# An attention kernel on eight cores: rounds of two quarters, the block diagonal of K written by DMAs

### What does this kernel compute?

```python
def modulated_linear(x, s, aff_w, aff_b, w, b):
    style = s @ aff_w.T + aff_b
    w_mod = w[None, :, :] * style[:, None, :]
    demod = jax.lax.rsqrt(jnp.sum(w_mod * w_mod, axis=2) + EPS)
    w_mod = w_mod * demod[:, :, None]
    return jnp.einsum('bni,boi->bno', x, w_mod) + b
...
kx = modulated_linear(x, s, k_aff_w, k_aff_b, k_w, k_b).reshape(B, N, H, D)
q = k = v = kx                       # B, N, H, D = 32, 512, 16, 32
scores = jnp.einsum('bnhd,bnjd->bnhj', q, k) / math.sqrt(D)
A = jax.nn.softmax(scores, axis=-1)  # over the 16 heads of one token
out = jnp.einsum('bnhj,bnjd->bnhd', A, v).reshape(B, N, F)
out = x + modulated_linear(out, s, o_aff_w, o_aff_b, o_w, o_b)
```

### What was edited?

Quarters go in eight rounds of two. TensorE does scores of both, attention of the two before, the transposes of both, and then two projections. The block diagonal of K is written, for rounds 1 to 7, by four DMAs of 128 KB each from `kt` into `kd`, issued by SyncE; only the first two quarters are still copied by VectorE. `kd` now holds two quarters in one buffer, so the DMAs of a round wait for the scores of the round before. K is stored to a scratch tensor in HBM by four DMAs of 256 KB and loaded back regrouped by four DMAs, into a single `kt_in`. The copies into `pt` are split: two on ScalarE, one on VectorE, one on GpSimd. The O projections are evicted by VectorE alone (times demod, plus x that GpSimd has already biased), where before those of two batches went through ScalarE and a GpSimd addition. The last batch is regrouped and projected in two halves of the tokens of each group, by 32 DMAs in place of 16.

```diff
+ROUNDS = NQ // 2
+FIRST_FILL = 2 * C
+FILLS = [[FIRST_FILL + 2 * r, FIRST_FILL + 2 * r + 1] for r in range(ROUNDS)]
+SPLITS = {0: ("k", B - 1), 3: ("o", 0), 5: ("o", 1), 7: ("o", 2)}
...
-        kt_in = sb("kt_in", [P, 2, H, P])
-        kd = sb("kd", [P, 2, PAIRS, G, BLK])
+        kt_in = sb("kt_in", [P, H, P])
+        kd = sb("kd", [P, G, 2 * PAIRS, BLK])
...
+        def k_store(eng, b, c):
+            return eng.dma_start(k_scratch[b, c], ks[:, b % 2, c, :])
+        def kt_load(eng, b, g):
+            src = k_scratch[b].rearrange("c (h d) n -> d (c h) n", d=D)
+            return eng.dma_start(kt_in[32 * g:32 * g + 32, :, :], src[:, :, P * g:P * g + P])
+        def kd_dma(eng, r, g):
+            rows, k = slice(32 * g, 32 * g + 32), 2 * r % Q
+            return eng.dma_start(kd[rows, g, :, :].rearrange("p n f -> p (n f)"),
+                                 kt[rows, QT * k:QT * k + 2 * QT, :].rearrange("p t h -> p (t h)"))
...
+            def diagonal(r):
+                sp.wait_ge(s["kt_ready"], 2 * r + 2)
+                sp.wait_ge(s["s_ps"], 2 * r)
+                for g in range(G):
+                    kd_dma(sp, r, g).then_inc(s["kd_landed"], DMA)
...
             load()
+            for c in range(C):
+                keep_k(0, c)
+            regroup_k(0)
+            for c in range(C):
+                keep_k(1, c)
+            diagonal(1)
+            regroup_k(1)
+            for c in range(3):
+                keep_k(2, c)
+            diagonal(2)
+            keep_k(2, 3)
+            regroup_k(2)
+            diagonal(3)
+            keep_k(3, 0)
+            keep_k(3, 1)
             regroup_out(0)
+            keep_k(3, 2)
+            diagonal(4)
+            keep_k(3, 3)
             regroup_k(3)
+            diagonal(5)
+            regroup_out(1)
+            store(0, 0)
+            diagonal(6)
...
-            for q in range(NQ):
-                scores(q)
-                values(q)
...
+            for r in range(ROUNDS):
+                scores(2 * r)
+                scores(2 * r + 1)
+                if r > 0:
+                    attention(2 * r - 2)
+                    attention(2 * r - 1)
+                values(2 * r)
+                values(2 * r + 1)
+                for p in FILLS[r]:
+                    projection(p)
...
-                for pair in range(4):
+                for pair in range(2):
                     rows = slice(32 * pair, 32 * pair + 32)
                     last = nc.scalar.activation(
...
+            def spread(q):
...
+                rows = slice(32 * 2, 32 * 2 + 32)
+                nc.vector.tensor_copy(
+                    pt[rows, q % 2, :, :, 32 * 2:32 * 2 + 32].rearrange("p g u f -> p u g f"),
+                    turned[rows, q % 2, :].rearrange("p (u g f) -> p u g f", u=OCT, g=G)).then_inc(s["pt_dve"], 1)
...
+            for r in range(ROUNDS):
+                if r > 0:
+                    pool.wait_ge(s["pt_pool"], 2 * r)
+                normalize(2 * r)
+                normalize(2 * r + 1)
+                spread(2 * r)
+                spread(2 * r + 1)
+                if r in (2, 4, 6):
+                    regroup_out(r // 2 - 1)
+                for c in range(2 * r % C, 2 * r % C + 2):
+                    add_bias(r // 2, c)
```

More of the change, by code:

```diff
@@ L52 @@
 CONSTS = IDENT + P
[L56 to L59, removed]
+HALF = P // 2
+ITEMS = [("k", b, c, None) for b in range(B) for c in range(C)]
+ITEMS += [("o", b, c, None) for b in range(B - 1) for c in range(C)]
+ITEMS += [("o", B - 1, c, half) for half in range(2) for c in range(C)]
 FIRST_O = B * C
 LAST_O = FIRST_O + (B - 1) * C
-FIRST_FILL = 2 * C - 1
-FILLS = [[FIRST_FILL], [FIRST_FILL + 1, FIRST_FILL + 2]] + [[FIRST_FILL + q + 1] for q in range(2, NQ - 2)]
-FILLS += [[], [FIRST_FILL + NQ - 1]]
 AFTER = FIRST_O + (B - 2) * C
[L74 to L88, removed]
+WARM_UPS = 9
+ROUNDS = NQ // 2
+FIRST_FILL = 2 * C
+FILLS = [[FIRST_FILL + 2 * r, FIRST_FILL + 2 * r + 1] for r in range(ROUNDS)]
+SPLITS = {0: ("k", B - 1), 3: ("o", 0), 5: ("o", 1), 7: ("o", 2)}
 def split_slot(kind, b):
     return b % 2 if kind == "k" else (B + b) % 2
-def four_banks(p):
-    return p < 2 * C or p >= AFTER
 def in_other_bank(p):
-    return four_banks(p) and p % 4 >= 2
+    return (p < 2 * C or p >= AFTER) and p % 4 >= 2
 def build(nc, x, consts_in, k_aff_t, k_w_t, o_aff_t, o_w_t, out):
@@ L184, in build, with by_group, half_of, oc_dma @@
         REGROUP = [(hh, g) for g in range(G) for hh in range(HC)]
[L186 to L204, removed]
+        OC_POOL = [hg for n, hg in enumerate(REGROUP) if n in (3, 6, 9, 11, 13, 15)]
+        OC_SP = [hg for hg in REGROUP if hg not in OC_POOL]
+        def by_group(tile):
+            return tile.rearrange("p (g t) -> p g t", g=G)
+        def half_of(tile, half):
+            return by_group(tile)[:, :, HALF * half:HALF * half + HALF]
+        def k_store(eng, b, c):
[7 more added lines that the diff above has]
+                                 kt[rows, QT * k:QT * k + 2 * QT, :].rearrange("p t h -> p (t h)"))
+        def oc_dma(eng, b, hh, g, t0=0, t1=P):
+            return eng.dma_start(oc[32 * hh:32 * hh + 32, :, P * g + t0:P * g + t1],
+                                 ot[32 * g:32 * g + 32, b % 2, hh:H:HC, t0:t1])
         block = ctx.enter_context(nc.Block())
@@ L224, in load, with keep_k @@
                     sp.dma_start(xs[:, b, :, :], x_v[b].rearrange("c p n -> p c n")).then_inc(x_loaded[b], DMA)
+            def keep_k(b, c):
+                sp.wait_ge(s["proj_out"], C * b + c + 1)
+                k_store(sp, b, c).then_inc(k_stored[b], DMA)
             def regroup_k(b):
[L228 to L232, removed]
+                sp.wait_ge(k_stored[b], C * DMA)
+                if b > 0:
+                    sp.wait_ge(s["kt_ready"], Q * b)
+                for g in range(G):
+                    kt_load(sp, b, g).then_inc(kt_landed[b], DMA)
@@ L241, in regroup_out @@
                     sp.wait_ge(s["split_lo"], C * (B + b))
[L242 to L255, removed]
@@ L257, in _, with regroup_last @@
-            load()
-            for b in range(3):
-                regroup_k(b)
+                for hh, g in OC_SP:
+                    oc_dma(sp, b, hh, g).then_inc(oc_landed[b], DMA)
+            def regroup_last(half):
+                sp.wait_ge(s["ot_ready"], NQ - 2 + 2 * half)
+                if half == 0:
+                    sp.wait_ge(s["split_lo"], C * (2 * B - 1))
+                for hh, g in OC_SP:
+                    oc_dma(sp, B - 1, hh, g, HALF * half, HALF * half + HALF).then_inc(oc_landed[B - 1 + half], DMA)
@@ L268, in _ @@
+            regroup_out(1)
+            store(0, 0)
+            diagonal(6)
+            for c in range(1, C):
+                store(0, c)
+            diagonal(7)
+            regroup_out(2)
+            for c in range(C):
+                store(1, c)
+            regroup_last(0)
+            regroup_last(1)
+            for b in range(2, B):
+                for c in range(C):
+                    store(b, c)
+            sp.wait_ge(s["stored"], B * C * DMA)
         @block.tensor
@@ L303, in projection @@
             def projection(p):
-                kind, b, c, t0, t1 = ITEMS[p]
+                kind, b, c, half = ITEMS[p]
                 w, w_lo = (wk, s["wk_lo"]) if kind == "k" else (wo, s["wo_lo"])
                 slot = split_slot(kind, b)
[L308 to L317, removed]
+                bank = (ps_a if in_other_bank(p) else ps_p)[:, p % 2, :]
+                if half is not None:
+                    bank = bank[:, 0:G * HALF]
+                operands = C * b if kind == "k" else C * (B + b) + (C if half else 0)
+                before = p - 4 if p < FIRST_FILL or p >= AFTER + 4 else p - 2
+                if p in (AFTER + 2, AFTER + 3):
+                    pe.wait_ge(s["ot_ready"], NQ - 2 + p % 2 + 1)
+                elif before < FIRST_O:
+                    pe.wait_ge(s["proj_out"], before + 1)
+                else:
+                    pe.wait_ge(s["o_out"], before - FIRST_O + 1)
                 for i in range(C):
                     if c == 0:
-                        pe.wait_ge(s["split_lo"], before + i + 1)
+                        pe.wait_ge(s["split_lo"], operands + i + 1)
                         if b == 0:
@@ L323, in projection @@
                     for a, d in ((0, 0), (0, 1), (1, 0)):
-                        last = nc.tensor.matmul(bank[:, p % 2, 0:t1 - t0], w[:, a, i, P * c:P * c + P],
-                                                split[:, slot, d, i, t0:t1], start=(i == 0 and a == d),
-                                                stop=(i == C - 1 and a == 1))
+                        moving = split[:, slot, d, i, :]
+                        if half is not None:
+                            moving = half_of(moving, half)
+                        last = nc.tensor.matmul(bank, w[:, a, i, P * c:P * c + P], moving,
```

(158 more changed lines are left out.)

218 lines of the change are left out of this document (63 added, 155 removed).

### Where does the old version spend its time?

How to read it: one execution, slowest core, us unless ns; L and a number is a source line. 1 busy time by engine, 2 the same in 40 slices (tenths; PEclk the granted TensorE clock), 3 DMA queues, 4 the chain that set the end, 5 groups by cost and what they waited for, 6 DMA issues and landing times.

```text
span 176.3 us, 4048 instructions; the slowest of 8 cores (174.0 to 176.3 us)
## 1 busy us (share of the span) xinstructions
PE 155.2 (88%) x1598; PEld 120.1 (68%) x1598; DVE 133.5 (76%) x251; ACT 111.4 (63%) x185; POOL 76.5 (43%) x82
## 2 busy tenths in 40 slices
PE   7939999999999889999989959978948963999993
PEld 5826886777777656767767647755736743788993
DVE  0068099758999999999969996999999689328432
ACT  2163499426569988798895797991888994025000
POOL 8160085910152327545370557672346596510000
PEclk9996999999999999999999987999996999699999
DMA  5899991710173004547035207601014614466322
GB/s 133 263 280 366 335 296 51 175 33 4 23 157 66 0 0 100 115 90 164 19 76 123 48 6 161 187 10 59 0 65 94 144 71 154 88 140 208 119 89 91
DMA packets 21139, 20.30 MB, mean 115 GB/s; under 512 B 2608, under 2 KB 15408, under 8 KB 21120
## 3 DMA queue, kind: packets, MB, share of 16 engines
q1 hardware_dynamic: 19936, 17.62, 36.5%
q0 software_dynamic: 1184, 2.43, 6.4%
HBM read 7.45 MB, written 4.19 MB: 66 GB/s over the span
## 4 chain that ended last, share of the span: by engine, by line
PE 37%; DVE 28%; SPq 9%; issue 8%; ACT 8%; DMA 7%; POOL 1%; DVEq 0%; ACTq 0%
PE ps_p L324 15%; PE ps_a L324 8%; DVE split L621 7%; DVE kd L677 5%; DMA ot<-in_k_w_t 4%; SPq L196 4%; PE ps_p L336 4%; ACT pt L512 4%; SPq L200 4%; DVE ex L701 4%; PE ps_a L336 3%; DVE mx L694 3%; DVE weights L726 3%; DVE pt L736 2%; DVE kt L662 2%
## 5 line engine op out<-in xcount | busy, mean ns | idle before, releaser
L828 POOL TENSOR_TENSOR weights<-ex,inv 128x512 f32<-128x512 f32 x16 | 20.2, 1260 | 57.1 <-DVE inv L718 57.1
L324 PE MATMUL ps_p<-split,wo 128*128 128x512 f32 (+1 forms) x168 | 39.6, 389 | 3.1 <-DVE split L621 2.4
L512 ACT ACTIVATE pt<-weights 32x512 f32<-32x512 f32 x60 | 37.5, 625 | 0.5
L324 PEld LDWEIGHTS ps_p<-split,wo 128*128 128x128 f32 x168 | 29.9, 203 | 10.4 <-issue 3.3
L324 PE MATMUL ps_p<-split,wk 128*128 128x512 f32 x120 | 30.2, 400 | 0.3 <-DVE split L621 0.3
L677 DVE COPY kd<-kt 32x512 f32<-32x512 f32 x64 | 27.1, 424 | 1.5
L377 PE MATMUL ps_a<-pt,vs 128*32 128x128 f32 x512 | 17.9, 281 | 9.9 <-issue 9.1
L324 PEld LDWEIGHTS ps_p<-split,wk 128*128 128x128 f32 x120 | 21.8, 188 | 7.0 <-issue 1.2
L377 PEld LDWEIGHTS ps_a<-pt,vs 128*32 128x32 f32 x512 | 13.6, 112 | 13.6 <-issue 13.3
L501 ACT ACTIVATE ex<-ex 128x512 f32<-128x512 f32 x16 | 10.1, 633 | 16.9 <-DVE ex L701 16.8
L351 PE MATMUL ps_s<-kd,kt 128*32 128x128 f32 x512 | 18.1, 284 | 0.8 <-DVE kd L677 0.5
(11 more groups left out here) (66 smaller groups left out, 223.4 us busy)
## 6 DMA issues: line engine op xcount, KB each, us to landing
xs<-in_x SPq DMA_DIRECT2D x3, 1024.0 KB, 17.2
out<-xs SPq DMA_DIRECT2D x12, 256.0 KB, 2.3
oc<-ot SPq DMA_DIRECT2D x45, 64.0 KB, 2.1
kt_in<-ks SPq DMA_DIRECT2D x22, 64.0 KB, 2.5
oc<-ot POOLq DMA_DIRECT2D x19, 64.0 KB, 2.6
ot<-in_k_w_t SPq DMA_DIRECT2D x4, 256.0 KB, 7.7
xs<-in_x SPq DMA_DIRECT2D x4, 256.0 KB, 7.8
oc<-in_o_w_t SPq DMA_DIRECT2D x1, 1024.0 KB, 14.4
```

What stands on the lines that cost most here:

```text
L324: last = nc.tensor.matmul(bank[:, p % 2, 0:t1 - t0], w[:, a, i, P * c:P * c + P], split[:, slot, d, i, t0:t1], start=(i == 0 and a == d), ...
L512: last = nc.scalar.activation(pt[rows, q % 2, :, :, 32 * pair:32 * pair + 32].rearrange("p g u f -> p u g f"), turned[rows, q % 2, :].rear ...
L828: nc.gpsimd.tensor_tensor(prob[:, r, :].rearrange("p (n j) -> p n j", j=H), ex[:, r, :].rearrange("p (n j) -> p n j", j=H), inv[:, r, :].u ...
```

### How fast was the old version?

| what | before |
|---|---|
| measured, median of 3 (lowest to highest) | 178.95 us (178.55 to 179.5) |
| the profiled execution | 178.12 us |
| span of its slowest core (all cores 174.0 to 176.3) | 176.3 us |
| TensorE busy | 155.2 us, 88% |
| VectorE busy | 133.5 us, 76% |
| ScalarE busy | 111.4 us, 63% |
| GpSimd busy | 76.5 us, 43% |
| DMA | 20.30 MB, 21139 packets |

### What was expected?

TensorE was to bound the kernel: rounds and last attentions to 133.5 us, 10 given back, final projections 27.1 less 1.5, span near 169; plus 2.5 for measurement, less 1 for overlap: 170.5 us, range 162 to 180.

### What happened to the run time?

Change in run time: +18.8%.

The changed kernel took 212.69 us (median of four runs, 212.06 to 213.26) where the kernel before took 179.05 us on the same chip. The ratio is 1.1878 (95% interval 1.1817 to 1.194): slower by 19%.

The account below looks back on a forecast made before the run.

Parts of the forecast that it names:

- The first mechanism: Diagonals of rounds 3, 4 and 5, queued on in-order SyncE behind K and output regroups: about 2, 4 and 2 us lost.
- The 2 us for a K regroup: Rounds 3 and 5: the K regroup stands ahead of their diagonals on SyncE, about 2 us each.
- So TensorE should set the pace: In the rounds: with VectorE and ScalarE relieved, TensorE limits, at 11.1 us a round.
- VectorE loses 13 us of work: VectorE over the kernel: diagonal copies and late copies go, pt copies and O evictions come, 13 us less.
- the prediction's sum had 1 us: Rounds in which VectorE splits operands: 1 us more, within the 10 us given back.
- The prediction began the rounds at 44.5 us: Start of the rounds: about 44.5 us, one late for K's trip through HBM.
- GpSimd's price of over 1.5 us: GpSimd's copies, in the feared slow case: over 1.5 us each, helping make each round 14 us.
- the strongest way to lose: All rounds: every diagonal late behind SyncE's queue and GpSimd's copies slow; rounds of 14 us, end near 186.
- 11.1 in the sum: TensorE's work in one round: two each of transposes, attention, scores and projection, 11.1 us.

### Why was the prediction wrong?

**Main cause.** The changed kernel made two engines that work in order wait for data on their way, and TensorE with them. SyncE issues the diagonals of K behind K and output regroups: TensorE waited 28.7 us for them. VectorE has the copy of K, which goes out to HBM and comes back, ahead of the next maximum: it waited 22.2 us, where before it was 2.1. Moving only the diagonals up in SyncE's order took the ratio to the kernel before from 1.188 to 1.086; leaving only the reload of K out took it to 1.044 (one execution, 190.12 against 182.08 us); both together took it to 1.021. So some 17 of the 19 points are these two, and the shares do not add up singly since the reload also delays the diagonals. The stretch from the first scores to those of quarter 14 says the same: 87.6 us before, 115.6 after, 99.6 with the diagonals moved up, 88.0 with the reload out as well (on three chips, on which the kernel before took 179 to 182 us). The last is a bound and not a kernel to use, since its scores are of the wrong K. Which part of the change makes K's way too long for its place (rounds of two quarters, or HBM in place of regroups within SBUF) was not tested. The single `kt_in` did not hold the loads in rounds 2 and 4: they were issued 0.02 us after the last store had landed.

**The first mechanism was seen, its size was not.** The prediction said that SyncE issues in order and that the diagonals of rounds 3, 4 and 5 stand behind regroups, worth 2 + 4 + 2 us. Measured were waits of 8.24, 7.00 and 8.88 us there, 24.1 in place of 8, and 2.85 and 1.77 us ahead of two others, 28.7 in all. The 2 us for a K regroup had not been added up link by link. In round 2 the links were: 7.0 us from the start of the scores to the end of K's last eviction (behind scores, an exponential and two attention evictions), 2.0 us for its store, 2.3 us to issue the four loads, 2.5 us to issue the four diagonals, and 6.21 us until the last of them landed, where this DMA takes 2.5 us in the median: 20.1 us in all. In the 6 us after their issue the DMA engines' busy tenths are nearly all 9 (the DMA part of the page, for 94.4 to 100.6 us of the kernel after):

```profile
DMA  9999999989799996999798989999899874645521
```

The four loads of K, 256 KB each, a K store and GpSimd's six output regroups were in flight with them. With the loads alone left out the same diagonals landed in 3.3 us in the median, and all waits for diagonals together halved, to 14.6 us. The Trainium skill, "DMA: Bandwidth & Descriptors", section "Issuing engines are not separate DMA queues", says that DMAs from all issuing engines run on the same 16 DMA engines and interleave. This trace agrees: GpSimd's six regroups beside SyncE's loads took 6.0 us to land in the median, and 2.5 us with the loads left out.

**The step that failed.** "So TensorE should set the pace" was drawn from busy sums alone: VectorE loses 13 us of work, hence it is free. Its work did fall, by 10.8 us (133.5 to 122.7). But the sum had no term for the time in which it stands in its own order before a copy whose data are under way, nor for what waits behind it. That wait was 22.2 us. With the diagonals in time the kernel was still 8.6% slower, and taking the reload out too removed 6.5 of these points. How it comes about shows in round 2 of the changed kernel: K's last chunk was evicted at 87.49 us and VectorE stood at the copy 3.2 us later, from 90.73; K was back at 98.04, after store, issue of the loads and landing. Before, K of batch 2 was regrouped from 66.80 us on and first copied at 80.27, without a wait. Moving that copy to the middle of the next round did not help either: 1.146 in place of 1.086, with 17.6 us of waiting for the diagonals come back.

**The splits.** For the rounds in which VectorE splits operands the prediction's sum had 1 us. In the kernel with both waits taken out, the three rounds behind four splits took 15.7, 19.7 and 13.8 us against 10.1 of the others, 18.9 us in place of 1. The other rounds are faster than two quarters before (some 12.5 us on average), yet over the whole stretch that kernel had gained nothing, 88.0 against 87.6 us. Its scores also began late, at 49.81 us where those of the kernel before began at 40.14, and its end was shorter; what is left is the 2 points. That the splits cost this much is read from the order of work in the trace; no run moved them.

**A loss behind the loss.** After the waits of 2.85 to 8.88 us ahead of rounds 2 to 5 TensorE ran the scores in 3.6 us instead of 1.95; the granted clock in 100.62 to 104.20 us was 0.50, the lower of the two levels, after 8.2 us without a matmul. Four rounds of that are 6.7 us, which the prediction did not have. With the diagonals moved up the scores of those rounds took 1.95 to 2.31 us, but the loss had in part moved: the second projections of rounds 3 and 4, now behind waits of 5.0 and 3.5 us for ScalarE's eviction, took 5.49 us each in place of 3.0, at a granted clock of again 0.50.

**The start.** The prediction began the rounds at 44.5 us; the scores started at 51.07. K of batch 0 was first copied from `kt_in` at 41.50 where it had been at 37.09, after a wait of 3.78 us for its way through HBM. The small operations that make the output factors stand behind its copies on VectorE and began at 46.38, and a projection of 4.53 us, which used to come behind the first scores, now waits for the first of them and stands before the scores.

**What was right.** Copies into `pt` cost 629, 559 and 751 ns on ScalarE, VectorE and GpSimd, so GpSimd's price of over 1.5 us, named as the danger, did not come. The other half of the strongest way to lose, each diagonal late behind SyncE's queue, is in part what happened: they were late ahead of five rounds, of which round 2's had waited for VectorE's copy, and rounds in the middle took 19 to 22 us rather than 14. A round's work was about as computed: 10.1 us in the kernel with both waits out, against 11.1 in the sum. And the end did get shorter: from the scores of quarter 14 to the last instruction it was 48.5 us before and 43.6 after.

### What carries over to other kernels?

When a DMA replaces a copy that an engine made in its own order, the question is not what it takes off that engine, but where its issue stands in the order of the issuing queue and which engine stands still until it lands. Here the first of these alone was worth ten of nineteen points. Follow one item around the loop (evict, store, load, copy, issue, land) with its start times, and compare the sum with the length of the round, before adding up busy times. Slack that looks idle in the profile before may be what hides such a trip; here that is a reading of the traces, since no run gave the slack back. Four operations put in a row on an engine cost what waits behind them, not only their own time.

### What did the runs show of the hardware?

- The same diagonal DMA of 128 KB took 2.5 us from issue to landing in the median, and 6.3 us (median of four) when four 256 KB loads of K and output regroups were in flight; with the loads left out, 3.3 us. A 64 KB DMA of GpSimd took 6.0 us beside the loads and 2.5 without them.
- The regroup of K by four loads of 256 KB, from 512 B runs in HBM, had a median of 5.1 us to landing, twice that of the 64 KB regroups within SBUF before (2.5 us), for four times the bytes each; its four issues took SyncE 2.2 us, where the twelve of a K regroup before spanned 7.8 us from the first to the last.
- After 8.2 us without matmuls the granted clock was 0.50 for the 3.58 us that followed, and 64 score matmuls took 3.64 us in place of 1.95. With the diagonals moved up, after 5.0 us without matmuls it was 0.50 in the 5.42 us that followed, and twelve projection matmuls took 5.49 us in place of 2.99.
